# Score products for the row maxima at 64 rows, two heads side by side on the array, with three PSUM banks for them and two for the transposed scores

**Profiler page.** The page is one execution under the profiler, slowest core; times in us unless marked ns, Lnnn a source line. Parts: engine busy times, 40 slices in busy tenths (PEclk is TensorE's granted clock), DMA queues, the critical chain, the costliest instruction groups (busy, mean ns, idle before and its releaser), DMA issues. The chain is left out here.

```text
span 2398.0 us, 27115 instructions
## 1 busy us (share of the span) xinstructions
PE 1912.5 (80%) x9142; PEld 901.9 (38%) x9142; DVE 1577.9 (66%) x3665; ACT 1042.2 (43%) x1734; POOL 699.6 (29%) x679
## 2 busy tenths in 40 slices
PE   2976987788589757679985888888887987997994
PEld 1322422332243223446653222322332232785663
DVE  4787777768676866645755576565566654573887
ACT  1433151234304214635541667656665655113664
POOL 3302700630161032014442213313224124024760
PEclk8987998889699878779996999998998997666997
DMA  7002200300030000021002101101101100003310
GB/s 200 1 21 56 48 2 25 80 18 21 13 91 1 21 8 1 1 85 36 5 17 79 42 18 40 43 16 34 52 17 27 29 3 7 11 2 109 12 9 36
DMA packets 54678, 79.88 MB, mean 33 GB/s; under 512 B 16865, under 2 KB 27736, under 8 KB 54305
## 3 DMA queue, kind: packets, MB, share of 16 engines
q1 hardware_dynamic: 44806, 69.14, 9.9%
q10 hardware_dynamic: 6426, 7.99, 1.6%
q0 software_dynamic: 3328, 1.28, 1.1%
HBM read 49.84 MB, written 24.68 MB: 31 GB/s over the span
## 5 line engine op out<-in xcount | busy, mean ns | idle before, releaser
L2475 DVE TENSOR_REDUCE f_half_max<-f_ring 128x1 f32<-128x512 f32 x512 | 334.0, 684 | 275.2 <-PE f_ring L2138 274.3
L2358 ACT ACTIVATE f_probs<-f_ST 128x512 f32<-128x512 f32 x512 | 293.0, 597 | 211.9 <-PE f_ST L2165 207.6
L2138 PE MATMUL f_ring<-f_stacks 96*128 96x512 bf16 x512 | 206.7, 404 | 52.9 <-DVE f_half_max L2475 25.8
L809 DVE TENSOR_REDUCE att_half_max<-att_ring 128x1 f32<-128x512 f32 x256 | 162.4, 684 | 85.9 <-PE att_ring L691 84.8
L2165 PE MATMUL f_ST<-f_stacks 99*128 99x512 bf16 x512 | 203.8, 403 | 11.8 <-ACT f_probs L2358 11.8
L792 ACT ACTIVATE att_probs<-att_ST 128x1024 f32<-128x1024 f32 x128 | 129.4, 1024 | 154.2 <-PE att_ST L716 154.0
L2182 PE MATMUL f_O<-f_probs,f_v_ext 128*32 128x512 f32 x1024 | 154.2, 678 | 0.1
L2138 PEld LDWEIGHTS f_ring<-f_stacks 96*128 96x128 bf16 x512 | 50.6, 99 | 246.7 <-DVE f_half_max L2475 151.6
L716 PE MATMUL att_ST<-stacks 96*128 96x512 bf16 (+1 forms) x512 | 137.3, 397 | 0.0
L734 PE MATMUL att_O<-att_probs,v_ext 128*64 128x512 f32 x512 | 132.0, 641 | 6.4 <-DVE att_den L828 5.0
L1279 DVE TENSOR_TENSOR loc_weighed<-loc_wide,l_pad 128x512 f32<-128x512 f32 x200 | 124.4, 683 | 14.6 <-PE loc_wide L1233 9.5
(11 more groups left out here) (595 smaller groups left out, 3693.4 us busy)
## 6 DMA issues: line engine op xcount, KB each, us to landing
f_stacks<-f_parts SPq DMA_DIRECT2D x192, 64.0 KB, 2.2
parts_dram<-l_parts SPq DMA_DIRECT2D x8, 768.0 KB, 3.6
stacks<-parts_dram SPq DMA_DIRECT2D x24, 256.0 KB, 9.7
stacks<-parts_dram ACTq DMA_DIRECT2D x24, 256.0 KB, 10.7
f_parts<-f_parts SPq DMA_DIRECT2D x8, 768.0 KB, 3.6
es_raw<-L_ffn_edge_index SPq DMA_DIRECT2D x8, 512.0 KB, 4.7
bm_mix<-mix SPq DMA_DIRECT2D x8, 512.0 KB, 9.4
xn_cm<-x SPq DMA_DIRECT2D x4, 512.0 KB, 3.6
```

The source lines that it names most:

```text
L809: nc.vector.tensor_reduce(half_max[:, h % 2, t, n:n + 1], ring[:, i % RING], AX.X, ALU.max, negate=True).then_inc(reduced, 1)
L2138: nc.tensor.matmul(ring[:, i % RING], f.stacks[0:STACK, 0, at, t * P:(t + 1) * P], f.stacks[0:STACK, 1, at, n * BANK:(n + 1) * BANK], star ...
L2358: nc.scalar.activation(f.probs[:, s % PROBS, n * BANK:(n + 1) * BANK], ST[:, i % HALVES], ACT.Exp).then_inc(probs_ready, 1)
L2475: nc.vector.tensor_reduce(f.half_max[:, h % 2, t, n:n + 1], ring[:, i % RING], AX.X, ALU.max, negate=True).then_inc(reduced, 1)
```

**Old kernel.**

- median of 3 runs: 2399.32 us (2396.82 to 2401.18)
- profiled execution: 2399.74 us, span 2398.0 us
- TensorE (PE) busy: 1912.5 us, 80%
- VectorE (DVE) busy: 1577.9 us, 66%
- ScalarE (ACT) busy: 1042.2 us, 43%
- score products for the maxima, 512: 206.7 us busy, 404 ns each, first at 1283.2 us, last at 1981.4 us
- maxima from them, 512: 334.0 us busy, 684 ns each
- transposed products, 512: 203.8 us busy, 403 ns each

**Computes.**

```python
def global_mha(x, in_w, in_b, out_w, out_b, nh):
    ...
    scores = jnp.einsum('bqhd,bkhd->bhqk', q, k) / np.sqrt(hd).astype(np.float32)
    attn = jax.nn.softmax(scores, axis=-1)
    o = jnp.einsum('bhqk,bkhd->bqhd', attn, v).reshape(Bq, Sq, D)
    return o @ out_w.T + out_b
```

**Patch.** The products for the maxima now contract 64 rows instead of 96: two parts of the queries and two of the keys, four pairs of 16 rows, in a tile of their own, `max_stacks`. One head of a group has partitions 0 to 63, the other 64 to 127, and the two products are issued one after the other into the upper and the lower half of the array and into two banks. `ring` has three banks instead of two, `ST` two instead of three. TensorE issues both products at the start of a step, once two of the three banks are free; VectorE still takes one maximum in each half of a step; the shift rows of both heads come at the last two steps of a group. The scores run three steps ahead instead of two. `stacks` holds three groups instead of four, and SyncE loads `max_stacks` with 8 transfers of 64 KB for each group.

```diff
-    RING, HALVES = 2, 3
-    AHEAD = 2
+    RING, HALVES = 3, 2
+    AHEAD = 3
...
-    LOADS, LOAD_AFTER = 12, 8
+    LOADS, LOAD_AFTER, HELD = 12, 8, 3
+    MAX_LOADS, MAX_ROWS = 8, 64
...
-        self.stacks = sb("f_stacks", [P, 2, self.HEADS, N], BF16)
+        self.stacks = sb("f_stacks", [P, 2, self.HELD * self.SHARE, N], BF16)
+        self.max_stacks = sb("f_max_stacks", [P, 2, 2, N], BF16)
...
     def schedule(step, lo, hi):
-        new = [("s", h, t, n) for h, t in (divmod(r, NT) for r in range(lo, min(hi, B * HEADS * NT)))
-               for n in range(NC2)]
-        at_step[step] = list(range(len(items), len(items) + len(new)))
+        new = [("s", SHARE * g + j, r // NC2, r % NC2) for g, r in (divmod(q, IN_GROUP) for q in range(lo, min(hi, len(steps))))
+               for j in range(SHARE)]
+        at_step[step] = list(range(len(items), len(items) + len(new), SHARE))
         items.extend(new)
...
-        if (s + 1) % NT == 0 and s + IN_GROUP < len(steps):
-            schedule_rows(s, (s + IN_GROUP) // NT)
+        if s % IN_GROUP >= IN_GROUP - SHARE and s + IN_GROUP < len(steps):
+            schedule_rows(s, SHARE * (s // IN_GROUP + 1) + s % IN_GROUP - (IN_GROUP - SHARE))
...
         def scores(i):
+
             _, h, t, n = items[i]
-            at = h % HEADS
-            if h % SHARE == 0 and t == 0 and n == 0:
-                pe.wait_ge(stacked[at // SHARE], 16 * f.LOADS * (h // HEADS + 1))
-            ring_free(i)
-            nc.tensor.matmul(ring[:, i % RING], f.stacks[0:STACK, 0, at, t * P:(t + 1) * P],
-                             f.stacks[0:STACK, 1, at, n * BANK:(n + 1) * BANK], start=True,
-                             stop=True).then_inc(ring_ready, 1)
+            group = h // SHARE
+            if t == 0 and n == 0:
+                pe.wait_ge(max_stacked[group % 2], 16 * f.MAX_LOADS * (group // 2 + 1))
+            for j in range(SHARE):
+                ring_free(i + j)
+            for j in range(SHARE):
+                rows = slice(f.MAX_ROWS * j, f.MAX_ROWS * (j + 1))
+                nc.tensor.matmul(ring[:, (i + j) % RING], f.max_stacks[rows, 0, group % 2, t * P:(t + 1) * P],
+                                 f.max_stacks[rows, 1, group % 2, n * BANK:(n + 1) * BANK], start=True,
+                                 stop=True, tile_position=(f.MAX_ROWS * j, 0)).then_inc(ring_ready, 1)
...
-            new = at_step[s]
             for n in range(NC2):
-                for i in new[n * len(new) // NC2:(n + 1) * len(new) // NC2]:
-                    scores(i)
+                if n == 0:
+                    for i in at_step[s]:
+                        scores(i)
...
-            if t == NT - 1 and n == NC2 - 1:
-                parts(h)
+            if t == NT - 1 and n == NC2 - 1 and h % SHARE == SHARE - 1:
+                for j in range(SHARE):
+                    parts(h - (SHARE - 1) + j)
...
         for s in range(len(steps)):
-            new = at_step[s]
             for n in range(NC2):
-                for i in new[n * len(new) // NC2:(n + 1) * len(new) // NC2]:
-                    maximum(i)
+                for i in at_step[s]:
+                    for j in range(SHARE) if len(at_step[s]) > 1 else (n,):
+                        if len(at_step[s]) == 1 or n == 0:
+                            maximum(i + j)
                 beside.turn(NC2 * s + n)
...
+        def load_max_stacks(group):
+
+            b, g = divmod(group, GROUPS)
+            parted.wait(sp, b)
+            for h in range(SHARE):
+                own = slice(HD * (SHARE * g + h), HD * (SHARE * g + h + 1))
+                for i in range(2):
+                    to = f.MAX_ROWS * h + 2 * HD * i
+                    for j in range(2):
+                        part = f.parts_dram[b % 2, j, 0:2, own] if j == 1 else f.parts_dram[
+                            b % 2, j, i, own].unsqueeze(0).broadcast_to([2, HD, N])
+                        sp.dma_start(f.max_stacks[to:to + 2 * HD, j, group % 2, :], part).then_inc(max_stacked[group % 2], 16)
...
                 if s == last_step(group) + VISIT:
                     move(group)
-                if s == last_step(group) + f.LOAD_AFTER and group + GROUPS < all_groups:
+                if s == IN_GROUP * group + VISIT and group + 2 < all_groups:
+                    sp.wait_ge(ring_ready, last_pair[group] + SHARE)
+                    load_max_stacks(group + 2)
+                if s == last_step(group) + f.LOAD_AFTER and group + f.HELD < all_groups:
                     sp.wait_ge(st_ready, NC2 * (last_step(group) + 1))
-                    load_stacks(group + GROUPS)
+                    load_stacks(group + f.HELD)
```

More of the change, by code:

```diff
@@ L1839, in __init__, with slot, loads_before @@
         self.inverse_dram = nc.dram_tensor("f_inverses", [self.HEADS, N], F32).ap()
+    def slot(self, h):
+        return h % (self.HELD * self.SHARE)
+    def loads_before(self, b, slot, slots, each):
+        return 16 * each * len(range(slot, b * self.GROUPS, slots))
     def use_of(self, chain, b, i):
@@ L1891, in fourth_layer_stream @@
         count[item[0]] += 1
+    last_pair = {h // SHARE: i for i, (kind, h, *at) in enumerate(items) if kind == "s" and h % SHARE == 0}
     def last_step(group):
@@ L1900, in fourth_layer_stream @@
     (block, ring_ready, reduced, rows_off, parts_made, parts_ready, st_ready, probs_ready, mixed_ready, o_off,
-     moved_even, moved_odd, stacked_0, stacked_1, stacked_2, stacked_3, x0_ready, x0_off, x1_ready,
+     moved_even, moved_odd, stacked_0, stacked_1, stacked_2, max_stacked_0, max_stacked_1, x0_ready, x0_off, x1_ready,
      x1_off) = c.enter_context(stage(
          nc, "ring_ready", "reduced", "rows_off", "parts_made", "parts_ready", "st_ready", "probs_ready", "mixed_ready",
-         "o_off", "moved_even", "moved_odd", "stacked_0", "stacked_1", "stacked_2", "stacked_3", "x0_ready", "x0_off",
-         "x1_ready", "x1_off"))
-    moved, stacked = (moved_even, moved_odd), (stacked_0, stacked_1, stacked_2, stacked_3)
+         "o_off", "moved_even", "moved_odd", "stacked_0", "stacked_1", "stacked_2", "max_stacked_0", "max_stacked_1",
+         "x0_ready", "x0_off", "x1_ready", "x1_off"))
+    moved, stacked, max_stacked = (moved_even, moved_odd), (stacked_0, stacked_1, stacked_2), (max_stacked_0, max_stacked_1)
     def semaphore(name):
@@ L2161, in scores_transposed @@
             if m == 0 and n == 0:
+                pe.wait_ge(stacked[h // SHARE % f.HELD], 16 * f.LOADS * (h // SHARE // f.HELD + 1))
                 pe.wait_ge(rows_off, h + 1)
@@ L2164, in scores_transposed @@
                 pe.wait_ge(probs_ready, i - HALVES + 1)
-            nc.tensor.matmul(ST[:, i % HALVES], f.stacks[0:STACK + 3, 1, h % HEADS, m * P:(m + 1) * P],
-                             f.stacks[0:STACK + 3, 0, h % HEADS, n * BANK:(n + 1) * BANK], start=True,
+            nc.tensor.matmul(ST[:, i % HALVES], f.stacks[0:STACK + 3, 1, f.slot(h), m * P:(m + 1) * P],
+                             f.stacks[0:STACK + 3, 0, f.slot(h), n * BANK:(n + 1) * BANK], start=True,
                              stop=True).then_inc(st_ready, 1)
@@ L2334, in rows @@
                 at = 64 + 32 * n
-                last = nc.scalar.copy(f.stacks[STACK:STACK + 3, 0, h % HEADS, n * BANK:(n + 1) * BANK],
+                last = nc.scalar.copy(f.stacks[STACK:STACK + 3, 0, f.slot(h), n * BANK:(n + 1) * BANK],
                                       ring[at:at + 3, i % RING, :])
@@ L2476, in maximum @@
                                     negate=True).then_inc(reduced, 1)
-            if t == NT - 1 and n == NC2 - 1:
-                parts(h)
+            if t == NT - 1 and n == NC2 - 1 and h % SHARE == SHARE - 1:
+                for j in range(SHARE):
+                    parts(h - (SHARE - 1) + j)
         def parts(h):
             a, p_ = f.shift[:, h % 2], f.shift_parts[:, h % 2]
-            dve.wait_ge(reduced, NC2 * NT * (h + 1))
+            dve.wait_ge(reduced, NC2 * NT * SHARE * (h // SHARE + 1))
             link(nc.vector.tensor_tensor(a, f.half_max[:, h % 2, :, 0], f.half_max[:, h % 2, :, 1], ALU.min))
@@ L2641, in pre @@
                 if b >= 2:
-                    for loaded in stacked:
-                        sp.wait_ge(loaded, 16 * f.LOADS * (b - 1))
+                    for i, loaded in enumerate(stacked):
+                        sp.wait_ge(loaded, f.loads_before(b - 1, i, f.HELD, f.LOADS))
+                    for i, loaded in enumerate(max_stacked):
+                        sp.wait_ge(loaded, f.loads_before(b - 1, i, 2, f.MAX_LOADS))
                 sp.dma_start(f.parts_dram[b % 2, j].rearrange("s p n -> p s n"), f.parts[:]).then_inc(parted.sem, 16)
@@ L2677, in load_stacks @@
                     heads = slice(SHARE * g, SHARE * (g + 1))
-                    sp.dma_start(f.stacks[r * HD:(r + 1) * HD, j, heads, :], f.parts_dram[b % 2, j, part].rearrange(
-                        "(h r) n -> r h n", r=HD)[:, heads, :]).then_inc(stacked[g], 16)
```

(9 more changed lines are left out.)

**Estimate beforehand.** It took TensorE as the fullest engine (83 to 85% busy), the rest being mutual waiting of in-order streams. Gains of 45 and 15 us less 20 us given back made net 40 us: 2360 us, between 2315 and 2405.

**After the run.** Run time went up by 1.2%.

The kernel after takes 2429.34 us (median, 2420.47 to 2433.96), the kernel before 2398.07 us beside it: a ratio of 1.0124, 95% interval 1.0098 to 1.0151, so about 30 us slower. The forecast of 2360 us was wrong in its direction.

What follows compares the result with a forecast made beforehand.

Steps and rivals of the forecast that it cites:

- two score products should cost about 0.26 us instead of 0.44: Fourth layer's attention, TensorE: two score products side by side in the array's halves save 0.18 us a step, about 45 us.
- the extra loads lie off the path: Loads of max_stacks during the fourth layer's attention: claimed to lie off the path, with no time charged for them.
- 15 us gained: Score products' weight loads, waiting 146 us for maxima, much of it hidden: a third bank lets pairs start earlier, 15 us gained.
- 20 us given back: Transposed products with two banks wait more for ScalarE (18 us with three), and side work finds inputs later: 20 us lost.
- the first term: The gain from the third bank at score products' waits for maxima, 15 us, drawn from 146 us of weight loads.
- the net 5 us: Bank exchange in the attention stream: 15 us gained from the third bank against 20 us given back.
- The other side: Attention stream: halves don't overlap, or TensorE idles at low clock; saved 45 us vanish, 15 added, 2415 us; slower 0.20.

**Why the prediction was wrong.**

**The main cause of the outcome.** Two things are shown. The pairs save TensorE little, because each change of the array's tile costs 0.10 us and eats what the overlap gives: TensorE's busy time fell by 10.6 us, where 45 us were forecast. And the new transfers, slow by their shape, delay the stream at its start and at each image: with transfers of a faster shape the kernel took 2418.79 us, with the later transfers left out 2416.62 us, where it had taken 2429.34 us. Tile changes took most of the expected gain, and the transfers are part of the loss of 31 us: either repair leaves some 19 us of it, which no run sets apart. In the profiled executions, 30.2 us apart, the wait for the first load costs 9.2 us, the rest of the start 6.4 us, and the first 16 steps of images 1 to 3 23.9 us, while all other stretches give back 9.4 us.

**The step that failed first: "two score products should cost about 0.26 us instead of 0.44", 45 us in all.** No row showed the 0.26 us; it was assumed. The overlap itself was right: the second product starts 0.004 us after the first. What the term left out are the neighbours. By start distances at full clock a bare step (four products and no other work) took 0.22 for each of four products before, 0.88 us. After, with the pair between two transposed products, it takes 0.32 into the pair, 0.004 inside it, 0.32 out of it and 0.23 between the two transposed products: 0.87 us. Score products of 64 rows issued one by one, with no pair, put 0.32 us between every two starts and made the kernel 65 us slower than the same kernel with 96 rows (2457.84 against 2392.67 us). With the overlap taken out and both products left on the same 64 rows, the kernel became 41 us slower (2459.61 against 2418.79 us). So the overlap by itself is worth 41 us on the path, near the forecast 45; what failed is its price, for which the term had 0.04 us a step (0.26 against 0.22). An estimate of it: single products of 64 rows change the tile up to four times in a step and lost 65 us, pairs change it up to twice, which makes some 33 us of the 41. The Trainium skill, "TensorEngine Tiling (Array Packing)", section Key Properties, states that changing the tiling mode, and not just the tile, drains TensorE. The traces agree, at 0.10 us for each change.

The change into a pair does not cost that in every step. Directly behind the products with the values, which use tiles of 32 columns, a pair pays no more for the change into its tile than a single product did: it starts 1.00 us after the first of them (1511.94 to 1512.94 in the kernel after), where a score product of 96 rows started 0.99 us after it. With the same eight side products in between, the second transposed product then starts 2.44 us after the values (1511.94 to 1514.38), and 2.55 us in the kernel before:

```profile
...
1341.83 1.06 PE L2182 MATMUL f_O<-f_probs,f_v_ext 128*32 128x512 f32 x8
1342.82 0.39 PE L2138 MATMUL f_ring<-f_stacks 96*128 96x512 bf16 x1
...
1344.38 0.38 PE L2165 MATMUL f_ST<-f_stacks 99*128 99x512 bf16 x1
...
```

From the first transposed product on, 75 of 236 pairs stand directly behind values and 75 directly behind a transposed product, the others behind side work. At 0.11 us each the first make some 8 us (an estimate), close to the 10.6 us of busy time that were saved.

The price could have been read in the trace of the kernel before, whose own products change tiles in two places. TensorE's matmuls there:

```profile
...
1413.64 0.39 PE L2138 MATMUL f_ring<-f_stacks 96*128 96x512 bf16 x1
1413.87 0.38 PE L2165 MATMUL f_ST<-f_stacks 99*128 99x512 bf16 x1
1414.18 1.06 PE L2182 MATMUL f_O<-f_probs,f_v_ext 128*32 128x512 f32 x8
...
1417.85 0.37 PE L2033 MATMUL f_side<-f_att_t,spread 60*128 60x512 bf16 x1 [0.55 <-ACT f_att_t L2285]
1418.16 0.39 PE L2138 MATMUL f_ring<-f_stacks 96*128 96x512 bf16 x1
...
```

From a transposed product to the values, which use tiles of 32 columns, the starts are 0.31 us apart (1413.87 to 1414.18), and from a product of 60 rows to a score product also 0.31 (1417.85 to 1418.16), while a score and a transposed product are 0.23 apart (1413.64 to 1413.87).

**The step that made the shown part of the loss: "the extra loads lie off the path".** They were put at nothing without a reason; their shape, and not only their 64 KB each, decides. The source of each is two blocks of 16 rows, and the transfers kept 2 of 16 DMA engines busy, at 48 GB/s against 140 GB/s of the loads before. The Trainium skill, "DMA: Bandwidth & Descriptors", section "Why a DMA increments its semaphore by 16 and not by 1", states that a transfer runs on the largest number of engines, up to 16, that divides the slowest dimension of both its sides; for 2 blocks against 32 partitions that is 2. The trace agrees: a share of 0.13 of 16 engines. Two stretches then stand on the path. The first score product has to wait for the first group's load, 16.6 us after its issue instead of 7.4. And at images 1 to 3 the reload of the softmax's denominators queues behind such a load: VectorE waited 24.1 us for it in three waits, never in the kernel before, and held up maxima and pairs. With transfers of 16 rows the wait for the first load fell to 8.7 us, the waits for the denominators to 4.6 us and the kernel to 2418.79 us; with the later loads left out, the waits for the denominators vanished, 18.9 of the 23.9 us at the images came back and the kernel took 2416.62 us.

**Waits for banks: 15 us gained, 20 us given back.** The 146 us behind the first term were time in which the weight loads of score products waited, not weight loads (these were busy for 47.3 us). With single products of 96 rows the sign of the net 5 us was wrong: the exchange of banks alone made the kernel 0.25% faster (2392.67 against 2399.47 us); waits for maxima ahead of weight loads halved from 136.3 to 68.0 us, those for exponentials rose from 17.4 to 76.3 us. With pairs, over the same stretch, the waits for maxima fell only to 114.1 us.

**The other side, as the prediction put it.** It gave 2415 us for halves that don't overlap, or for waits for exponentials and a lower clock. The halves do overlap. The waits for exponentials did grow and the clock was lower: 0.88 and 0.89 granted in two stretches where it had been 0.92 and 0.94. But the exchange of banks alone brought both, and that kernel was a little faster: from 1345 to 2010 us it was granted 0.90, as the kernel after was, against 0.94 before. So that 2415 us lies near the measured time is luck. How much of the time the clock costs was not isolated; in the stretch ahead of the first transposed product, twice the filler products (products that only keep TensorE busy) brought the full clock back and 1.8 us.

**What the start showed besides.** 6.4 us were lost between the first score product and the first transposed one. 1.8 us of it came back with the filler products. Another 2.7 us lie in the schedule, by the traces; no run changed it: between the shift rows and the first transposed product it has four pairs, 4.9 us, where three single score products took 2.2 us.

**What stays open.** With the loads on all engines the kernel is still 0.63% (0.42 to 0.83) slower than before. The longer start (6.4 us) is in that, and the first 16 steps of image 3 (6.9 us, of which 4.6 us are one wait for the denominators). But several other stretches vary by 5 us between these kernels, at different granted clocks, and no run set that apart. One difference stands in the traces. From 1345 to 1985 us TensorE itself waited for maxima ahead of score products, with the loads on all engines (first line) and with the banks exchanged alone (second line), in total us, times and longest:

```profile
...
PE f_ring L2154 <- DVE f_half_max L2492: 37.0, 57, 4.6
...
PE f_ring L2138 <- DVE f_half_max L2475: 6.0, 8, 1.4
...
```

A pair starts only when two of the three banks are free, a single product when one is. The kernel before, with single products and two banks, waited 24.0 us here, the kernel after 52.5 us. These longer waits may take what the pairs save and more, but that is argued and not shown: no run changed how many banks a pair waits for, and the three steps of lead and the three groups in `stacks` were not tried alone either.

**What to carry to other kernels.**

Price a product on part of the array with its neighbours: read the start distances where the trace already changes tiles, and count changes per step against what the overlap saves; a pair between full-height products pays twice, and behind products whose tile differs anyway only once. Several pairs in a row would share the two changes, which no run here tried. Count a new transfer by the number of engines that its outermost dimension gives it, and look at what stands behind it in the same queue. When a large saving comes out as a loss, cut both traces at the same instructions: a loss at a few places has another cause than one in every step.

**What the runs showed of the hardware that was not expected.**

- A product on 64 rows next to one on 96 or 99 rows starts 0.32 us from it instead of 0.22, in both directions, although it has less to contract; so does a product of 60 rows in the kernel before. Directly behind products on tiles of 32 columns a pair of 64 rows starts no later than a product of 96 rows did (1.00 and 0.99 us after the first of eight).
- Eight transfers of 64 KB with an outermost dimension of 2 move 48 GB/s on 2 engines. Split into 16 rows each, they reach 72 GB/s at a DMA share of 0.30: the sixteen smaller transfers take 7.3 us to issue, and 512 KB in 7.3 us are these 72 GB/s: the issue then bounds them.
